# Layer 0 of a four-layer model as one stage: normalisation by chunks, preparation as jobs inside the steps, two attentions as 128 steps of one pipeline

**Profiler page.** The page is one execution under the profiler, slowest core; times in us unless marked ns, Lnnn a source line. Parts: engine busy times, 40 slices in busy tenths (PEclk is TensorE's granted clock), DMA queues, the critical chain, the costliest instruction groups (busy, mean ns, idle before and its releaser), DMA issues. The chain is left out here.

```text
span 1767.8 us, 31971 instructions
## 1 busy us (share of the span) xinstructions
PE 1572.4 (89%) x10950; PEld 1089.6 (62%) x10950; DVE 1182.9 (67%) x3106; ACT 1002.0 (57%) x2683; POOL 375.5 (21%) x386
## 2 busy tenths in 40 slices
PE   4799999979999999899999987788879957899986
PEld 2577777746666666577787765555546733555653
DVE  5599998947777777455554533777633358899964
ACT  2488887736666666454454443144443427888955
POOL 1100000000000000100222034322443410888830
PEclk8899999979999999899999998799999979899998
DMA  4000000030000000300000012300011130333200
GB/s 142 1 1 1 1 2 25 1 118 1 1 1 1 1 1 1 112 1 1 16 18 18 20 55 89 117 1 2 19 39 55 48 89 10 89 84 96 84 25 24
DMA packets 43980, 62.50 MB, mean 35 GB/s; under 512 B 7576, under 2 KB 29920, under 8 KB 43008
## 3 DMA queue, kind: packets, MB, share of 16 engines
q1 hardware_dynamic: 39280, 51.08, 9.7%
q0 software_dynamic: 4544, 9.38, 1.5%
HBM read 49.88 MB, written 15.75 MB: 37 GB/s over the span
## 5 line engine op out<-in xcount | busy, mean ns | idle before, releaser
L607 ACT ACTIVATE probs<-psum_all,pair_negmax 128x256 f32<-128x256 f32 x512 | 235.8, 473 | 159.3 <-DVE pair_negmax L711 87.5
L2116 POOL TENSOR_TENSOR weighted<-state,c_all 128x512 f32<-128x512 f32 x128 | 163.6, 1298 | 77.8 <-DVE state L2126 61.2
L711 DVE TENSOR_REDUCE pair_negmax<-psum_all 128x2 f32<-128x512 f32 x192 | 123.6, 685 | 58.3 <-PE psum_all L522 58.3
L2126 DVE TENSOR_TENSOR_SCAN state<-decay,psum_all 128x512 f32<-128x512 f32 x128 | 149.0, 1199 | 14.3 <-PE psum_all L2044 11.4
L737 DVE TENSOR_SCALAR probs<-probs,pair_recip 128x256 f32<-128x256 f32 x512 | 146.2, 349 | 4.5
L522 PE MATMUL psum_all<-keys,queryT 64*128 64x256 f32 x1024 | 144.6, 402 | 2.5 <-ACT probs L607 2.5
L618 ACT ACTIVATE probsT<-psum_all 128x512 f32<-128x512 f32 x256 | 140.0, 611 | 0.7 <-PE psum_all L533 0.5
L547 PE MATMUL psum_all<-probsT,values 128*64 128x256 f32 x1024 | 138.8, 392 | 0.0
L533 PE MATMUL psum_all<-ident,probs 128*128 128x128 f32 x1024 | 133.1, 273 | 2.8 <-ACT probsT L618 1.8
L533 PEld LDWEIGHTS psum_all<-ident,probs 128*128 128x128 f32 x1024 | 119.1, 141 | 18.1 <-issue 4.4
L522 PEld LDWEIGHTS psum_all<-keys,queryT 64*128 64x128 f32 x1024 | 92.7, 190 | 54.3 <-issue 46.4
(11 more groups left out here) (369 smaller groups left out, 3237.0 us busy)
## 6 DMA issues: line engine op xcount, KB each, us to landing
c_all<-c_rows SPq DMA_DIRECT2D x64, 256.0 KB, 3.3
slots<-slot_fill_dram SPq DMA_DIRECT2D x2, 2535.0 KB, 13.9
ring<-slots SPq DMA_DIRECT2D x18, 260.0 KB, 2.9
keys<-found SPq DMA_DIRECT2D x16, 256.0 KB, 4.8
up<-up_dram SPq DMA_DIRECT2D x1, 2048.0 KB, 7.9
down<-down_dram SPq DMA_DIRECT2D x1, 2048.0 KB, 12.4
up<-up_dram SPq DMA_DIRECT2D x1, 1408.0 KB, 6.4
found<-values,dest POOLq DMA_INDIRECT x78, 2.2
```

What stands on the lines that cost most here:

```text
L607: nc.scalar.activation(k.probs[:, 2 * (u % PAIR_BUF) + j, t, :], k.psum[score_bank(u, j)][:, SEQ * t:SEQ * (t + 1)], ACT.Exp, bias=k.pair_ ...
L711: nc.vector.reduce_max(k.pair_negmax[:, u % 2, SUB * j:SUB * (j + 1)], src, AXX, negate=True).then_inc(s.negmax_ready, 1)
L2116: nc.gpsimd.tensor_tensor(w.weighted[:, u % RING, :], w.state[:, u % RING, :], w.c_all[:, u // L3_DC % C_RING, :], ALU.mult)\
L2126: nc.vector.tensor_tensor_scan(w.state[:, u % RING, :], w.decay[:, u % L3_RING, :, :].rearrange("p b n -> p (b n)"), k.psum[u % PARTS_RING ...
```

**Old kernel.**

- time, median of 3 (range): 1765.11 us (1765.05 to 1767.13)
- span of the profiled execution: 1767.8 us
- PE busy in the span: 1572.4 us (89%)
- DVE busy: 1182.9 us (67%)
- ACT busy: 1002.0 us (57%)
- first scores of the first attention start: 65.74 us
- first scores of the second attention start: 382.19 us

**Task.**

```python
xn = _layernorm(x)
# attention: 16 heads, two-step projections
q = xn @ wq @ fcq_w + fcq_b;  k = xn @ wk @ fck_w + fck_b;  v = xn @ wv @ fcv_w + fcv_b
a = softmax(q k^T / 8) v;  attn = a @ fco_w + fco_b
# ffn: light branch on layernorm(xn), heavy branch on rmsnorm(xn)
def forward(x, ...):                                  # x is xn
    light = light_attn(x, ln_g, ln_b, w_qkv_l, w_out_l)     # windows of 64, neighbours on both sides
    sq, iq = route(x, rt_q, NQ, min(NQ * FETCH_K, SEQ))     # 50 rounds of coordinate descent, then top_k
    skv, ikv = route(x, rt_kv, NKV, min(NKV * FETCH_K, SEQ))
    routed_out = heavy_attn(x[iq], x[ikv], skv, rms_g, w_q_h, w_kv_h, null_kv, w_out_h) * sq
    out = broadcast(null_q);  out[iq] = routed_out
    return light + out
```

**Change tried.** The four stages become one function, `layer0_stage`, with one block.

- x is loaded in four chunks, each with its own semaphore; the weights come in three further groups. VectorE takes statistics and normalises chunk by chunk. The light and the heavy normalisation of `xn` no longer read `xn` for statistics: both factors are worked out from the first variance, GpSimd scales the rows, and a job turns them per sequence ("norm_turn", in steps 8, 12, ..., 36).
- The preparation (transposes of `xn`, fused weights, folding, biases, logits) is a list of jobs, six ahead of the first step in banks of their own, the others in steps 0 to 6. All descents run in steps 7 to 56, and the 16 ranks two a step in steps 61 to 68.
- Both attentions are steps 0 to 63 and 64 to 127 of one pipeline. The projections of the second attention's first sequence are jobs in late steps of the first one. `xb` and its copies are gone: jobs read `xnT`, `xlT`, `xrT`.
- The two fills of DRAM slots are issued after the weights and no longer at the start of the second attention. Folding uses zero-padded 128-row weights, 8 products in place of 16.

```diff
+GROUPS = 2 * SEQS
+DESCENT_FROM = 7
+ROUTE = Names(scores=DESCENT_LAST, weights=DESCENT_LAST + 1, turn=DESCENT_LAST + 2, columns=DESCENT_LAST + 2,
+              ranks={DESCENT_LAST + 5 + n: (2 * n, 2 * n + 1) for n in range(BATCH)}, choice=DESCENT_LAST + 5 + BATCH)
+def layer0_jobs():
+    U = GROUPS * PAIRS
+    before += [("x_turn", 0, 0), ("fused", 0, 0), ("fused", 0, 2), ("pair", 0, 0), ("pair", 0, 1), ("values", 0, 0)]
+    for step, jobs in enumerate(([("fused", 0, 1), ("x_turn", 0, 1)], [("fused", 0, 3), ("fold_turn", 0, 0)], [("fold", 0, 0), ("fold", 0, 1)],
+                                 [("bias", 0, 0)], [("x_turn", 0, 2)], [("x_turn", 0, 3)], [("logits", 0, 0)])):
+        late[step] += jobs
...
+        if not ffn:
+            late[PAIRS * g - 5].append(("values", g, 0))
+            continue
+        for i, job in enumerate((0, 2, 1, 3)):
+            late[PAIRS * g - 5 + i].append(("values", g, job))
+        late[PAIRS * g - 1].append(("null_scores", g, 0))
...
     for q in range(SEQS):
+        late[PAIRS + 4 * q].append(("norm_turn", q, 0))
...
-def pair_attention_stage(nc, k, b, c, fills=()):
+def layer0_stage(nc, k, w, loads):
...
+    def job_bank(job):
+        return k.psum[JB - number[job] if number[job] < len(before) else JB]
...
+                sp.dma_start(k.x[:, 0:CT, :], x[:, 0:CT, :]).then_inc(s.x_loaded_0, 16)
...
+                for c in range(1, CHUNKS):
+                    sp.dma_start(k.x[:, CT * c:CT * (c + 1), :], x[:, CT * c:CT * (c + 1), :]).then_inc(x_loaded[c], 16)
...
+                pool.wait_ge(s.bias_summed, 1)
+                pool.wait_ge(s.x_normed, TILES)
+                nc.gpsimd.tensor_tensor(k.x[:, :, :], k.x[:, :, :], w.obias[:, :].unsqueeze(1).to_broadcast([P, TILES, P]), ALU.add)\
+                    .then_inc(s.bias_added, 1)
...
+                            nc.gpsimd.tensor_scalar(w.norm_rows[q % 2][:, SUB * half + t, :], k.xn[:, n, :], w.norm_scale[:, half, n:n + 1], None, ALU.mult)\
...
-                    if n >= 1:
+                    if n >= len(before):
                         wait_saved(pe, order[n - 1])
...
+                    elif u == 0:
+                        for job in before:
+                            wait_saved(pe, job)
...
+                root(0)
+                root(1)
+                do(before[0])
+                root(2)
+                root(3)
+                act.wait_ge(s.moments_ready, 2)
+                nc.scalar.activation(w.norm_scale[:, :, :], w.norm_scale[:, :, :], ACT.Sqrt).then_inc(s.scales_ready, 1)
+                nc.scalar.preload_act_table_set("natural_log_exp_and_others")
+                for job in before[1:]:
                     do(job)
...
+                def chunk_statistics(c):
+                    dve.wait_ge(x_loaded[c], 16)
+                    tiles = range(CT * c, CT * (c + 1))
+                    for t in tiles:
+                        step.add(nc.vector.bn_stats(k.stats[:, t, :], k.x[:, t, :]))
...
+                chunk_statistics(0)
+                for c in range(1, CHUNKS):
+                    chunk_statistics(c)
+                    chunk_norm(c - 1)
+                chunk_norm(CHUNKS - 1)
+                second_scales()
                 for job in before:
                     do(job)
...
-        layer_norm_stage(nc, k, loads, first=d["x"])
-        layer0_prepare_stage(nc, k, w)
...
-        pair_attention_stage(nc, k, 0, main)
...
-        pair_attention_stage(nc, k, 0, routed, fills=(k.slots_1, k.slots_2))
+        layer0_stage(nc, k, w, (first_loads, fold_loads, main_loads, more_loads))
```

More of the change, by code:

```diff
@@ L366 @@
 SEQS = BATCH
-ROUTE = Names(scores=DESCENT_STEPS + 1, exp=DESCENT_STEPS + 1, weights=DESCENT_STEPS + 2, turn=DESCENT_STEPS + 3,
-              ranks={DESCENT_STEPS + 5 + n: (n,) for n in range(10)} | {SEQS * PAIRS + i: (10 + 2 * i, 11 + 2 * i) for i in range(3)}, choice=SEQS * PAIRS + 3)
-def pair_jobs(ffn):
-    before, early, late = [], [[] for _ in range(SEQS * PAIRS + 4)], [[] for _ in range(SEQS * PAIRS + 4)]
-    for q in range(SEQS):
-        for p in range(PAIRS):
-            u = PAIRS * q + p
-            (before if u < 2 else early[u - 2]).append(("pair", q, p))
-        values = [("values", q, i) for i in range(2 * SUB if ffn else 1)] + [("null_scores", q, 0)] * ffn
-        for i, job in enumerate(values):
-            (before if q == 0 else late[PAIRS * q - 5 + i]).append(job)
-        if ffn:
-            late[PAIRS * (q + 1) + 1].append(("null_probs", q, 0))
-    if not ffn:
-        late[ROUTE.turn].append(("route_turn", 0, 0))
+GROUPS = 2 * SEQS
@@ L386, in pair_jobs @@
     return before, early, late
-def pair_attention_stage(nc, k, b, c, fills=()):
-    ffn = c.kind == "l0ffn"
-    U = SEQS * PAIRS
+def layer0_stage(nc, k, w, loads):
+    U = GROUPS * PAIRS
     T_AFTER, V_AFTER, O_AFTER = 2, 3, 4
     YB, TA, OB, JB = 3, 4, 6, 7
-    before, early, late = pair_jobs(ffn)
+    before, early, late = layer0_jobs()
     steps = range(U + 4)
@@ L399, in pair_attention_stage, with is_ffn @@
     number = {job: i for i, job in enumerate(order)}
-    inputs = 2 if ffn else 1
-    jb = k.psum[JB]
+    first_loads, fold_loads, main_loads, more_loads = loads
+    def job_bank(job):
+        return k.psum[JB - number[job] if number[job] < len(before) else JB]
+    def is_ffn(g):
+        return g >= SEQS
     def by_act(job):
-        what, _, i = job
-        return what == "null_probs" or (what == "values" and ffn and i % 2 == 1)
+        what, g, i = job
+        return what in ("x_turn", "fused", "norm_turn", "null_probs") or (what == "values" and is_ffn(g) and i % 2 == 1)
     def saved_count(job):
         return sum(by_act(j) == by_act(job) for j in order[:number[job] + 1])
-    def last_input_job(q):
-        return [job for job in order if job[1] == q and job[0] not in ("null_probs", "route_turn")][-1]
     def masked(u):
-        return ffn and u % PAIRS < PAIRS // 2
+        return is_ffn(u // PAIRS) and u % PAIRS < PAIRS // 2
     def nulled(u):
-        return ffn and u % PAIRS >= PAIRS // 2
+        return is_ffn(u // PAIRS) and u % PAIRS >= PAIRS // 2
     def nulled_count(u):
-        return PAIRS // 2 * (u // PAIRS) + max(u % PAIRS - PAIRS // 2 + 1, 0)
+        return PAIRS // 2 * (u // PAIRS - SEQS) + max(u % PAIRS - PAIRS // 2 + 1, 0)
     def score_bank(u, j):
@@ L457, in _ @@
[L457 to L472 removed]
+                nc.gpsimd.memset(w.wv_turned[:, :, :], 0.0).then_inc(s.zeroed, 1)
@@ new lines, in _ @@
+                nc.gpsimd.memset(w.null_out[:, :], 0.0).then_inc(s.zeroed, 1)
+                nc.gpsimd.memset(k.null_probsT[:, :], 0.0).then_inc(s.zeroed, 1)
+                pool.wait_ge(s.main_loaded, 16 * len(main_loads))
+                nc.gpsimd.tensor_scalar(w.qkbias[:, 0, :], w.qkbias[:, 0, :], HD ** -0.5, None, ALU.mult).then_inc(s.scaled, 1)
+                pool.wait_ge(s.weights_loaded, 16 * len(more_loads))
+                for weights in (w.qkv_h, w.qkv_l):
+                    nc.gpsimd.tensor_scalar(weights[:, 0, :], weights[:, 0, :], HD ** -0.5, None, ALU.mult).then_inc(s.scaled, 1)
@@ new lines, in _ @@
+                pool.wait_ge(s.scales_ready, 1)
+                for q in range(SEQS):
+                    if q >= 2:
+                        wait_made(pool, ("norm_turn", q - 2, 0))
+                    for half in range(2):
+                        for t in range(SUB):
+                            n = SUB * q + t
+                            nc.gpsimd.tensor_scalar(w.norm_rows[q % 2][:, SUB * half + t, :], k.xn[:, n, :], w.norm_scale[:, half, n:n + 1], None, ALU.mult)\
+                                .then_inc(s.rows_normed, 1)
@@ L485, in do @@
-                    if what == "pair":
-                        src = xb[:, 1 if ffn and i >= 4 else 0, :]
-                        nc.tensor.matmul(jb[:, 0:SEQ], c.wq(i), src, start=True, stop=True)
-                        last = nc.tensor.matmul(jb[:, SEQ:2 * SEQ], c.wk(i), src, start=True, stop=True)
-                    elif what == "values" and ffn:
+                    if what == "x_turn":
+                        pe.wait_ge(s.x_normed, CT * (i + 1))
+                        for j in range(CT):
+                            last = nc.tensor.transpose(jb[:, P * j:P * (j + 1)], k.xn[:, CT * i + j, :], k.ident[:, :])
+                    elif what == "fused":
+                        pe.wait_ge(s.fold_loaded, 16 * len(fold_loads))
+                        last = nc.tensor.matmul(jb[:, :], w.inT[:, i // 2, :], w.fc[:, i // 2, CHUNK * (i % 2):CHUNK * (i % 2 + 1)], start=True, stop=True)
+                    elif what == "fold_turn":
+                        for o in range(PAIRS):
+                            last = nc.tensor.transpose(jb[:, HD * o:HD * (o + 1)], w.fc[:, 2, P * o:P * (o + 1)], k.ident[0:HD, 0:HD])
+                    elif what == "fold":
+                        wait_saved(pe, ("fold_turn", 0, 0))
+                        pe.wait_ge(s.main_loaded, 16 * len(main_loads))
```

(126 more changed lines are left out.)

366 lines of the change are left out of this document (138 added, 228 removed).

**Outcome.** New time over old: 0.9843, so faster.

The kernel after takes 1738.42 us (median of 4 runs, 1735.14 to 1740.82), beside 1766.12 us for the kernel before in the same comparison. The ratio is 0.9843, with a 95% interval of 0.9826 to 0.9861: 27.7 us faster.

The account below looks back on a forecast made before the run. TensorE was taken to bound the first attention's steps, with no engine full ahead of them or between the attentions. Gains of 42 and 17 us less 21 given back made 38 us: 1727 us, expected between 1712 and 1743.

Parts of the forecast that it names:

- the two places of the gain: Ahead of the first attention's steps, 42 us gained, and between the two attentions, about 17 us gained.
- the place of the loss: In the pipeline's steps, where TensorE is full and moved jobs cost time: 21 us given back, ranks on VectorE included.
- The start: Ahead of the first attention: first scores near 24 us in place of 65.74, 42 us gained.
- The handover: Between the attentions, 360 to 390 us: idle and low-clock work becomes full steps at full clock, about 17 us gained.
- two ranks a step: In the rank steps: two ranks a step fill VectorE in eight steps, 3 us given back.
- The work of jobs in full steps: In steps where TensorE is full: transposes 5.7 us, logits about half of 3.63, fused, fold and bias about 5; together 13.
- The logits: Among the jobs moved into steps: 3.63 us before, about half at full clock.
- The queue in one bank: In the steps: jobs in one bank wait for each other's copies, which ScalarE makes late in its step; 5 us.
- GpSimd stretching the steps: In 128 steps: GpSimd's scaling adds 0.4 us each, 51 us, giving 1778 us; chance of a slower kernel 0.03.

**Why the prediction was right, and where its sum was off.**

The prediction was 1727 us within 1712 to 1743; 1738.42 was measured. The direction, the two places of the gain and the place of the loss were right. The main cause of the outcome is the earlier start: the first scores moved from 65.74 to 27.47 us, 38.3 us, since the preparation stage, which held 34.4 us of the timeline with no scores in it (23.76 to 58.15 us), no longer stands ahead of them. This is read from the two timelines; no run puts that stage back by itself, and what chunked loading and the cheaper second normalisation add is not separated. The main cause of the missing 11 us is that jobs in the steps cost far more than their price: steps 0 to 37 give back 29.5 us, where 18 were forecast for the jobs and their queue.

- The start (first scores at 24 us, 42 us gained): 27.47 us, 38.3 gained. The estimate had the second scales, their root and the table load done at 17 us, and the copies of the fused weights behind them. They were done at 21.3: VectorE still had three of the four chunks to do at 9.98 us, 2.6 us each, and its chain ended at 19.7. With the copies put first the first scores came at 23.5 us, and the kernel took 3.5 us less.
- The handover (17 us gained, 3 lost to two ranks a step): 16.4 us net, where that makes 14. Right, slightly low. With four empty steps put back between the attentions the kernel took 9.8 us more, so most of it is the pipeline that no longer drains. What the ranks cost was not measured by itself; moving them two steps earlier won 1.1 us.
- The work of jobs in full steps (13 us): this term was too small. The norm jobs' transposes took 4.9 us: leaving the norm jobs out won 11.75 us by the steps, and moving only their copies, which removes their wait, 6.8 of these. In steps 0 to 6 TensorE's rows for the jobs sum to 13.5 us at full clock. The logits among them took 3.63 us: the prediction halved that, as if the time before had been one at half clock, but the granted clock in that row was 1.00 before too. Bias and null output are 3.09 more. Together 18.4 us.
- The queue in one bank (5 us): the step that failed. It was seen, and priced at less than half. The eight norm jobs alone lost 6.8 us, because ScalarE's copy of one stood behind its part of the routing descent, and the next projections waited for the bank; with that copy moved ahead the kernel took 7.3 us less. In steps 0 to 6 the loss of 17.7 us beyond the jobs' 13.5 leaves 4.2. So 11.0 us went to the queue, and to the lower clock behind its gaps, where 5 were forecast; with the 18.4 of work that is the 29.5 up to rounding. More could be won back than was lost there, since the kernel before had waits and half clock in its first steps too (12.1 us for steps 0 to 2, of which 10.2 busy, at a granted clock of 0.75): with six jobs in free banks steps 0 to 2 fell from 21.8 to 14.1 us, and 7.0 were kept.
- The clock inside the steps was not in the sum. Between the queue's gaps TensorE had the lower level for much of 33 to 46 us, and scores of 1.14 us took 2.08: steps 0 to 6 kept it busy for 43.3 us, where the same work took 37.9 at full clock in the run with three reorders (named below). Free banks removed the gaps and the lower level with them; idle products ahead of step 0 did not keep the clock up in step 1, where the gaps remained.
- GpSimd stretching the steps, the way to a slower kernel, did not happen: with the norm jobs' wait removed, a step in which it scales rows for 2.36 us lasts 4.49 us, and one without 4.46.

The sum as measured: 38.3 for the start, 16.4 for the handover, 0.8 between steps 38 and 58, less 17.7 in steps 0 to 6 and 11.8 in steps 7 to 37: 26.0 us in layer 0. The remaining 1.7 us to the measured 27.7 are within the spread of the runs (1735.14 to 1740.82). The execution that was profiled is the slowest of the four, and its steps 0 to 2 last 1.2 us longer than in three other runs that have them unchanged (21.8 and 20.5 us), so 17.7 and the 4.2 can be 1.2 too high.

Three reorders together (the fused weights' copies first, six early jobs in free banks, the norm jobs' copies ahead of the descent), with the ranks two steps earlier, give 1716.92 us: 21.5 us below the kernel of this change. They change the order of work and its banks alone.

**What to carry to other kernels.**

Work that is moved from a lonely stage into a full pipeline costs its own time and the place of its copy in the queue of the engine that makes it: read from the trace how far behind the product that copy will stand, and who waits for the bank. Put such copies ahead of work that nobody waits for, or the job in a bank that is still free; here that was worth 13 to 14 us by the two edits' leads (6.8 for the copies put ahead, 5.8 to 7.0 for the free banks), with the jobs' own work unchanged. Early in a pipeline there are such banks, since the later stages of it do not run yet.

**What the runs showed of the hardware that was not expected.**

The clock fell behind small gaps. In step 1 of the kernel after TensorE idled twice, for 0.97 and 0.69 us, and was busy for 2.35 of the 4 us from 36 to 40 at a granted clock of 0.93; the clock was then 0.50 from 40 to 46 us. With six jobs in free banks these gaps were gone, and it was 1.00 from 32 us on. It is not always so long: in the run that moves only the norm jobs' copies, whose first steps and gaps are the same, the granted clock was 1.00 again from 44 us on, and step 2 lasted 7.7 us and not 8.8. In the run with more idle products ahead of the first steps, two gaps of 1.11 and 0.69 us were followed by no fall (1.00 from 34 to 42 us). In the run that makes the fused weights before the first transposes, an idle stretch of 2.2 us ahead of the first scores, behind 4.00 of 4.00 busy us, was followed by four microseconds at 0.50.
